# A third buffer for the streamed weight slices of a feed-forward network

## The edit

A third buffer `wc2` of the same size is laid behind the temporaries, with a semaphore of its own, `dw2`. The slices now go round three buffers; a transfer waits for the slice three before it, where it waited for the slice two before it, and the count that the matmuls wait for is taken by three. The order of the slices and when they are marked as done are as they were.

```diff
+        ("wc2", [128, 4096], BF16, B0 + 144 * KB),
...
-    need = max(B0 + 2 * NHC * W * 2, B0 + 144 * KB)
+    need = max(B0 + 2 * NHC * W * 2, B0 + 152 * KB)
...
-                 "dxa", "dxb", "dw0", "dw1", "dsp", "dxr", "dout"]
+                 "dxa", "dxb", "dw0", "dw1", "dw2", "dsp", "dxr", "dout"]
...
 def ffn_slice_dma(p, st, dr, which, idx):
     k = st["ffn_dma"]
-    buf = p.t["wc0"] if k % 2 == 0 else p.t["wc1"]
-    sem = "dw0" if k % 2 == 0 else "dw1"
-    if k >= 2:
-        done = st["wslice_done"].get(k - 2)
+    buf = p.t[("wc0", "wc1", "wc2")[k % 3]]
+    sem = ("dw0", "dw1", "dw2")[k % 3]
+    if k >= 3:
+        done = st["wslice_done"].get(k - 3)
         if done is not None:
             p.w("G", "pe", done)
     p.dma("G", buf[:, :], dr[which][idx], sem)
...
 def ffn_slice_use(p, st):
     k = st["ffn_slice"]
-    buf = p.t["wc0"] if k % 2 == 0 else p.t["wc1"]
-    sem = "dw0" if k % 2 == 0 else "dw1"
-    p.w("T", sem, 16 * (k // 2 + 1))
+    buf = p.t[("wc0", "wc1", "wc2")[k % 3]]
+    sem = ("dw0", "dw1", "dw2")[k % 3]
+    p.w("T", sem, 16 * (k // 3 + 1))
```

## What the kernel has to compute

```python
def _tlin(x, w, s):
    return jnp.einsum('bsi,oi->bso', x, w) * s
h = silu(_tlin(x, w1_w, w1_s)) * _tlin(x, w2_w, w2_s)      # 1024 -> 4096, twice
h = gelu(_tlin(h, h1_w, h1_s), approximate=False)          # 4096 -> 4096
h = gelu(_tlin(h, h2_w, h2_s), approximate=False)          # 4096 -> 4096
return _tlin(h, w3_w, w3_s)                                # 4096 -> 1024
```

## Where the time went without the edit

| | |
|---|---|
| time, median of 3 runs (lowest to highest) | 8521.97 us (8176.42 to 8664.82) |
| the profiled execution: its time / span of the slowest core | 8171.88 us / 8170.3 us |
| TensorE matmul busy | 5988.9 us, 73% |
| weight load / VectorE / ScalarE / GpSimd busy | 36% / 27% / 21% / 3% |
| mean granted TensorE clock, slowest core | 0.848 |
| chain that ended last | PE 66%, DVE 15%, DMA 7%, ACT 5%, issue 4% |
| of it, DMA into wc from w1, w2 and w3 | 5% |
| issue to landing of a slice (median): h1, h2 / w1, w2, w3 | 8.9 us / 10.1 us |

### One profiled run, no edit

How to read it: one execution, slowest core, us unless ns; L and a number is a source line. 1 busy time by engine, 2 the same in 40 slices (tenths; PEclk the granted TensorE clock), 3 DMA queues, 4 the chain that set the end, 5 groups by cost and what they waited for, 6 DMA issues and landing times.

```text
span 8170.3 us, 123721 instructions; the slowest of 8 cores (8140.9 to 8170.3 us)
## 1 busy us (share of the span) xinstructions
PE 5988.9 (73%) x50768; PEld 2911.5 (36%) x50768; DVE 2173.3 (27%) x3032; ACT 1711.3 (21%) x2637; POOL 208.0 (3%) x386
## 2 busy tenths in 40 slices
PE   4633346999993679999646434469999936799996
PEld 2211123445551334455322111234555513354553
DVE  2355533100003331001223565331001133210012
ACT  1211133211112331111112111332111123211111
POOL 0000000000000000000000000000000000000000
PEclk8665678999996889999866656789999968899998
DMA  3210022344442224444331100123444412244443
GB/s 69 46 42 21 11 52 47 68 78 75 76 98 57 42 58 78 75 77 78 73 78 46 43 21 11 52 52 68 78 73 78 94 57 51 54 78 75 77 78 78
DMA packets 97193, 503.15 MB, mean 62 GB/s; under 512 B 7360, under 2 KB 15744, under 8 KB 48512
## 3 DMA queue, kind: packets, MB, share of 16 engines
q0 software_dynamic: 68224, 394.56, 27.2%
q1 hardware_dynamic: 28416, 100.67, 3.5%
HBM read 856.11 MB, written 33.55 MB: 109 GB/s over the span
## 4 chain that ended last, share of the span: by engine, by line
PE 66%; DVE 15%; DMA 7%; ACT 5%; issue 4%; another core or an unknown queue 1%; DVEq 1%; POOL 0%; ACTq 0%; SPq 0%; POOLq 0%
PE psb L78 56%; PE psb L57 5%; DMA wc<-w_t 5%; PE psb L80 5%; DVE ltmp L100 4%; DVE normsb L128 3%; ACT sq L89 2%; ACT ltmp L89 2%; DVE xa L100 1%; DVE ltmp3B L100 1%; DMA xpr<-xp_hbm 1%; DVE a L114 1%; DMA xbf<-x 1%; DVE y L100 1%
## 5 line engine op out<-in xcount | busy, mean ns | idle before, releaser
L78 PE MATMUL psb<-a,wc 64*128 64x512 bf16 x10240 | 2227.6, 378 | 52.4 <-DMA wc<-h_t 39.6
L80 PE MATMUL psb<-a,wc 64*128 64x512 bf16 x10240 | 2227.7, 378 | 0.0
L78 PE MATMUL psb<-b,wc 64*128 64x512 bf16 x8192 | 1773.8, 377 | 12.0 <-ACT b L89 12.0
L80 PE MATMUL psb<-b,wc 64*128 64x512 bf16 x8192 | 1773.8, 377 | 0.0
L78 PEld LDWEIGHTS psb<-a,wc 64*128 64x128 bf16 x10240 | 965.8, 94 | 1161.7 <-issue 76.0
L78 PE MATMUL psb<-xnw,wc 64*128 64x512 bf16 x4096 | 961.3, 395 | 481.9 <-DMA wc<-w_t 420.1
L78 PEld LDWEIGHTS psb<-b,wc 64*128 64x128 bf16 x8192 | 771.1, 94 | 850.6 <-issue 19.6
L100 DVE TENSOR_TENSOR ltmp<-ltmp,psb 128x512 f32<-128x512 f32 x640 | 440.0, 688 | 2264.4 <-ACT ltmp L89 2218.4
L80 PEld LDWEIGHTS psb<-a,wc 64*128 64x128 bf16 x10240 | 965.6, 94 | 0.0
L80 PE MATMUL psb<-xnw,wc 64*128 64x512 bf16 x4096 | 962.1, 396 | 0.0
L89 ACT ACTIVATE ltmp<-psb 128x512 f32<-128x512 f32 x704 | 420.8, 598 | 2421.8 <-PE psb L80 2392.7
(11 more groups left out here) (118 smaller groups left out, 4081.8 us busy)
## 6 DMA issues: line engine op xcount, KB each, us to landing
wc<-h_t POOLq DMA_DIRECT2D x256, 1024.0 KB, 8.9
wc<-w_t POOLq DMA_DIRECT2D x96, 1024.0 KB, 10.1
xb<-x SPq DMA_DIRECT2D x16, 2048.0 KB, 9.8
xpr<-xp_hbm SPq DMA_DIRECT2D x16, 2048.0 KB, 14.3
xp_hbm<-xp SPq DMA_DIRECT2D x8, 2048.0 KB, 9.9
out<-outt SPq DMA_DIRECT2D x8, 2048.0 KB, 7.0
xbf<-x POOLq DMA_DIRECT2D x8, 1024.0 KB, 8.8
WA<-wk POOLq DMA_DIRECT2D x2, 2048.0 KB, 26.1
```

The source lines that it names most:

```text
L78: self.h.matmul(outA, lhsT[0:64, :], rhs[0:64, :], start=start, stop=stop, tile_position=(0, 0))
L80: ins = self.h.matmul(outB, lhsT[64:128, :], rhs[64:128, :], start=start, stop=stop, tile_position=(64, 0))
```

## Forecast, written ahead of the run

The prediction took TensorE to set the pace of the feed-forward windows, standing still for slice transfers. Second landings (123 us) and the h1 prefetch (17 us) took 140 us off 8172, giving 8032; it predicted 8035 us, range 7975 to 8120.

## On the chip

The edit saved 1.9% of the run time.

The ratio of the changed kernel's time to that of the kernel before is 0.9808, with a 95% interval of 0.9792 to 0.9823. Against the profiled execution's 8171.88 us that is a gain of 157 us, 145 to 170 us by the interval. The profiled execution of the changed kernel has a span of 8015.7 us on its slowest core, 154.6 us less than the 8170.3 us before, and a mean granted clock of 0.855 there.

What follows compares the result with a forecast made beforehand.

Steps and rivals of the forecast that it cites:

- the wait for the transfer issued second is what goes: At the w1/w2 slab boundaries, the second landing of each pair vanishes and one exposed transfer stays at each of 28 boundaries.
- the queue serves the needed slice first: At slab boundaries, the needed w2 slice is transferred with the w1 slice after next queued behind it.
- 4.4 us a boundary and 123 us: At the w1/w2 slab boundaries, the gain from losing the second landing: 28 x 4.4 = 123 us.
- the first h1 slice would be there: At the start of h1, the first slice is prefetched, saving about 4.2 us in each of four windows, 17 us.
- the last write of `a` would be the next thing to wait for: Ahead of the first h1 matmul, TensorE waits for this write, which ends about 4.2 us before that matmul's old start.
- the transfers of h1, h2 and w3 were hidden already: In the h1, h2 and w3 stages, transfers already run hidden; the sum has no gain for them.
- The way to the other side: Needed slice and follower land together, gaining nothing; third slice delays xpr 9 us a window: 8208 us; over 2% slower: 0.03.
- The sum: Over the whole kernel, 140 us off the profiled 8172 us, so 8032 us.
- the 2% line: For the whole kernel's time, chances: faster by over 2% 0.25, within 2% 0.72, slower by over 2% 0.03.

## Review

### Why the prediction was right or wrong

A slab is the matmuls on one w1 and one w2 slice, of 1 MB each; the w1/w2 stage has 8 slabs in each of four windows, and so 7 boundaries in each, 28 in all. The main cause of the outcome: at each of these boundaries TensorE waits for one weight transfer where it waited for two in a row, 9.8 us in place of 15.0 on the slowest cores. That is 146 us of the 154.6 us between the two profiled spans. A kernel with the old two buffers whose second slice at each boundary was cut to 1/32 of its columns waited 10.05 us a boundary and took 8034.9 us against 8171.0 us, nearly the same gain; the third buffer is worth the passing of one slice.

- That the wait for the transfer issued second is what goes, and the one issued first stays: right. 28 waits are left, and the chain runs through the first transfer.
- That the queue serves the needed slice first, with the one behind it costing it nothing: right. When the changed kernel issued the second one a quarter of a slab later, the wait was 9.7 us, the same.
- The size of it, taken as 4.4 us a boundary and 123 us: this is the step that failed, a term that was too small. It measured 5.2 us a boundary and 146 us between the slowest cores, 5.05 us and 141 us on the mean of the eight. The 4.4 us was the difference of two links of the chain, 14.65 and 10.23 us, each counted from its own issue. But the second transfer is issued 0.52 us after the first, and that link stands in the chain by itself. With it the difference is 4.9 us and the term 138 us, close to the mean core; the kernel with the small second slice gives 4.8 to 4.95 us. The waits in the trace before said the same, since they hold the issue too: 15.0 us for a pair and 39.6 / 4 = 9.9 us for the first h1 slice. The last few us are of the cores: the slowest one before had waited 420.7 us, the other seven 407.5 to 418.2.
- That the first h1 slice would be there, and that the last write of `a` would be the next thing to wait for: right. Its size was put at 4.2 us a window, 17 us. It measured 9.9 - 7.4 = 2.5 us, 10 us in all, and the changed kernel with its h1 and h2 slices held to the slice two before them was slower by 8 to 15 us. Two things made the term too large. The 4.2 us ran up to the first matmul, but 0.46 us pass from the last write to that matmul in any case (from 1436.61 in the chain of the changed kernel). And the first window was read for all: its wait was 11.1 us, the others' 9.4 to 9.7.
- TensorE's half clock after each stall, for which the sum had no term, did not change: the granted clock was 0.50 of full speed for some 5 us after the restart, and the matmuls concerned were busy for 964.6 us, before 961.3.
- That the transfers of h1, h2 and w3 were hidden already, so that a lead there gives nothing: right. With the h1 and h2 slices held to the slice two before them, the four waits for the first h1 slice came back, 38.5 us, and no other wait for a slice. Of w3 the trace before has at most one wait, of 0.6 us; no run held w3 alone.
- The way to the other side, two transfers sharing the queue and a third one delaying the load of `xpr`, the input of a window's layer norm: neither was seen in the changed kernel. `xpr` landed after a median of 14.1 us, before 14.3. Such a delay exists, though: with a fourth buffer, whose first slice is issued just behind `xpr` in two windows, ScalarE waited 7.7 and 6.7 us longer there.
- The sum: 8032 us, a gain of 140 us, was forecast, a gain of 157 us (145 to 170) was measured. The two errors, +23 and -7 us, make the difference. They have opposite signs, so the total came nearer than its largest term did, which is luck. The gain is 1.9% with an interval of 1.8 to 2.1%, so the runs don't tell on which side of the 2% line it lies. The chances, 0.72 for within and 0.25 for faster, leaned on a sum that was only 24 us short of that line, and its largest term alone was 23 us off.

### What to carry to other kernels

Count the ring of buffers against what one step consumes: with two slices freed and two wanted together, a third buffer can bring one early and leaves the other exposed whole, and only a fourth closes the gap. Before counting all of the exposed time as the prize, look at how far the evictions, in which ScalarE and VectorE empty the PSUM banks, lag when the stall ends: here they needed 7.4 us after the last matmul of a stage, the stall after the change was still 9.8 us, and so the 5.2 us taken off came through whole, while of the next 9.8 us, taken off by a fourth buffer, a third came back as waits for PSUM banks. When two links of a chain are compared, add the issue that stands ahead of the second, and read the same link in another window.

### What the runs showed that was not expected

The stall was a time in which the evictions caught up. With the stalls gone, in the kernel with four buffers (7830.6 us), ScalarE and VectorE were the pace of the w1/w2 stage at 32.5 us a slab, though busy for only 15.3 and 17.0 us of it, against 27.6 us for TensorE alone.
